# Graph layer with attention and two of eight experts: edge loads, value product and batch norm moved to other places of the program

### What is the reference?

```python
def _build_mat(rots, idx_i, idx_j, ndim):        # each edge turns two rows of a 256 x 256 matrix
    def step(mat, t):
        i, j, theta = t
        c = jnp.cos(theta); s = jnp.sin(theta)
        ri = mat[i]; rj = mat[j]
        mat = mat.at[i].set(c * ri - s * rj)
        mat = mat.at[j].set(s * ri + c * rj)
        return (mat, None)
    mat, _ = jax.lax.scan(step, jnp.eye(ndim), (idx_i, idx_j, rots))
    return mat.T

def _L0_mix_ref(feature, W_qk, b_qk, W_v, b_v, gamma, beta):
    query, key = feature @ W_qk[0] + b_qk[0], feature @ W_qk[1] + b_qk[1]
    value = feature @ W_v + b_v
    lam = softmax(key, over rows).T @ value      # 256 x 256
    bn = (lam - mean) * rsqrt(var + 1e-5) * gamma[:, None] + beta[:, None]
    return query @ bn                            # mean, var of each row of lam

xn = _layernorm(x)
x = x + xn @ _build_mat(edge_weight, src, dst) + _L0_mix_ref(xn, ...)
x = x + ffn(_layernorm(x))    # router, top 2 of 8 experts, W1 256 x 512, gelu, W2 512 x 256
```

### Which lines change?

SyncE issues the edge loads behind the second chunk of rows, instead of GpSimd, and later chunks no longer wait for them. VectorE counts the rest of the edges before its first mix step. P is turned while events are placed and scaled with the value product's result, which stands behind the last put. Batch norm's statistics and factors stand around the reading of the pairs (`own_keys`, `own_values`, `own_sums`), and ScalarE applies them. The added row is made before the loop, behind six warm-up products instead of fourteen; the base product is made transposed between the last applications, and the two summands are merged before one transpose, which ten products on the identity now precede. The lines that change, with long removed blocks cut:

```diff
         col0b = chunk(D, dt=BF16)
+        PT, base_T = [chunk(KB, D) for _ in range(2)]
+        lam = R1[:, at_both - KB * D:at_both].rearrange("p (k d) -> p k d", k=KB)
         found_at = Carve(R1)
...
                 c = 8 * i
-                if i == 2:
-                    sp.wait_ge(S["edges"], 96)
                 sp.dma_start(x_all[:, c:c + 8, :], xg_src[:, c:c + 8, :]).then_inc(S[f"xld{i}"], 16)
...
             load_half(1)
-            for i in range(1, FULL // 8):
+            load_x(1)
+            for dstt, s in ((hi_raw.bitcast(I32), src), (hj_raw.bitcast(I32), dst), (h_theta, edge_weight)):
+                sp.dma_start(dstt, s[0:HP * HL].rearrange("(p l) -> p l", p=HP)).then_inc(S["edges_h"], 16)
+            for dstt, s in ((i_raw, src), (j_raw, dst), (theta, edge_weight)):
+                for into, out_of in zip(parts_of(dstt), parts_of(s.rearrange("(p l) -> p l", p=EP))):
+                    sp.dma_start(into, out_of).then_inc(S["edges"], 16)
+            for i in range(2, FULL // 8):
                 load_x(i)
...
                 link(nc.gpsimd.memset(padd[:, c:c + 1], -1.0))
-            for dstt, s in ((hi_raw.bitcast(I32), src), (hj_raw.bitcast(I32), dst), (h_theta, edge_weight)):
-                nc.gpsimd.dma_start(dstt, s[0:HP * HL].rearrange("(p l) -> p l", p=HP)).then_inc(S["edges_h"], 16)
-            for dstt, s in ((i_raw, src), (j_raw, dst), (theta, edge_weight)):
-                for into, out_of in zip(parts_of(dstt), parts_of(s.rearrange("(p l) -> p l", p=EP))):
-                    nc.gpsimd.dma_start(into, out_of).then_inc(S["edges"], 16)
             pool.wait_ge(S["consts"], 1)
...
                 nc.scalar.activation(onehot[:, c % RING, :], onehot[:, c % RING, :], ACT.Relu, bias=1.0, scale=-1.0).then_inc(S["onehot_ok"], 1)
+            def turned_back(into, done):
+                act.wait_ge(S["pe"], done)
+                nc.scalar.activation(into, TB.rearrange("p (a b) -> p a b", a=KB), ACT.Copy).then_inc(S["act"], 1)
             for c in range(NCH):
...
                     onehot_rows(c, c + 1 - c // 4)
+                if c == 9:
+                    turned_back(PT, P_TURNED)
                 if c == 24:
...
             pair_angles(1)
+            turned_back(wqT, WQ_TURNED)
+            table_of(ACT.Sqrt)
+            act.wait_ge(S["lamstats_ok"], 1)
+            nc.scalar.activation(small[:, 4:6], mvl[:, :, 1], ACT.Sqrt, bias=eps).then_inc(S["act"], 1)
+            act.wait_ge(S["lamstats_ok"], 2)
+            for kb in range(KB):
+                last = nc.scalar.activation(bn[:, kb, :], lam[:, kb, :], ACT.Identity, bias=small[:, 10 + kb:11 + kb], scale=small[:, 8 + kb:9 + kb])
+            last.then_inc(S["bn_ok"], 1)
...
             apply_v(n, 1)
-            act.wait_ge(S["lamstats_ok"], 1)
-            nc.scalar.activation(small[:, 4:6], small[:, 6:8], ACT.Sqrt, bias=eps).then_inc(S["act"], 1)
+            act.wait_ge(S["pe"], BASE)
+            nc.scalar.activation(base_T, bank[1].rearrange("p (a b) -> p a b", a=KB), ACT.Copy).then_inc(S["comb_moved"], 1)
             apply_v(n, 2)
-            act.wait_ge(S["pe"], 5)
-            nc.scalar.activation(comb[:, :, 0:D], bank[0].rearrange("p (a b) -> p a b", a=KB), ACT.Copy).then_inc(S["comb_moved"], 1)
+            table_of(ACT.Sqrt)
...
             row_stats("xld1", 8, 16).then_inc(S["xstats_ok"], 1)
+            count_rest()
             mix_step(0)
             scales(3)
-            count_rest()
             count_head()
...
                 TS(n_groups_i[:, :], bad[0:1, 8:9], float(RAWS), 1.0, ALU.mult, ALU.add).then_inc(S["ngroups"], 1)
-                for h, gs in enumerate(HALVES):
-                    m, at = len(gs), slice(gs[0], gs[-1] + 1)
...
-                    tl(nc.vector.tensor_reduce(ab[:, at, :], got[:, 0:m], AX_X, ALU.add))
+                dve.wait_ge(S["pe"], VALUES)
+                for kb in range(KB):
+                    last = STT(lam[:, kb, :], bank[5][:, kb * D:(kb + 1) * D], rsum[:, kb:kb + 1], bvB[:, :], ALU.mult, ALU.add)
+                tl(last)
+                for kb in range(KB):
+                    last = nc.vector.bn_stats(lamstats[:, kb, :], lam[:, kb, :])
+                tl(last)
+                for kb in range(KB):
+                    last = nc.vector.bn_aggr(mvl[:, kb, :], lamstats[:, kb, :])
+                last.then_inc(S["lamstats_ok"], 1)
+                def of_half(h):
+                    m, at = len(HALVES[h]), slice(HALVES[h][0], HALVES[h][-1] + 1)
+                    return m, at, bank[2 + h][:, 0:3 * HS * m].rearrange("p (g w k) -> p g w k", g=m, w=3)
+                def own_keys(h):
+                    m, at, u = of_half(h)
+                    return TT(eqk[:, 0:m], u[:, :, 2, :], slotkey[:, at].rearrange("p (g a) -> p g a", a=1).broadcast_to([P, m, HS]), ALU.is_equal)
+                def own_values(h):
+                    m, at, u = of_half(h)
+                    return TT(got[:, 0:m], u[:, :, 0:2, :], eqk[:, 0:m].rearrange("p g (a k) -> p g a k", a=1).broadcast_to([P, m, 2, HS]), ALU.mult)
+                def own_sums(h):
+                    m, at, u = of_half(h)
+                    return nc.vector.tensor_reduce(ab[:, at, :], got[:, 0:m], AX_X, ALU.add)
+                bn_scale, bn_shift = small[:, 8:10], small[:, 10:12]
+                dve.wait_ge(S["edge_pe"], U_A)
+                tl(own_keys(0))
+                tl(own_values(0))
+                tl(own_sums(0))
+                dve.wait_ge(S["act"], LAM_ROOTS)
+                nc.vector.reciprocal(bn_scale, small[:, 4:6])
+                dve.wait_ge(S["edge_pe"], U_B)
+                tl(own_keys(1))
+                TT(bn_scale, bn_scale, bng_c[:, :], ALU.mult)
+                tl(own_values(1))
+                STT(bn_shift, mvl[:, :, 0], -1.0, bn_scale, ALU.mult, ALU.mult)
+                tl(own_sums(1))
+                TT(bn_shift, bn_shift, bnb_c[:, :], ALU.add).then_inc(S["lamstats_ok"], 1)
                 dve.sem_inc(S["pair_dve"], 1)
...
             last.then_inc(S["M_ready"], 1)
+            dve.wait_ge(S["wload"], 16 * 10)
+            for kb in range(KB):
+                last = TS(wrg[:, kb, :], wr_s[:, kb, :], gam_c[:, kb:kb + 1], None, ALU.mult)
+            last.then_inc(S["wrg_ok"], 1)
             dve.wait_ge(S["xn_ready"], NG12 + 1)
...
             weighted_sum(NG12)
+            nc.vector.reciprocal(rsum[:, :], gsum[:, :, QS - 1])
             nc.vector.tensor_copy(rows16, t_of)
...
                 first_guess(k1)
-            link = own
-            dve.wait_ge(S["wload"], 16 * 10)
...
-            dve.sem_inc(S["pn_ok"], 1)
             pl = own
             pl(nc.vector.memset(comb[:, :, AVG:DC], 0.0))
-            pl(nc.vector.memset(addparts[:, :], 0.0))
-            dve.wait_ge(S["pe"], 2)
...
-            dve.wait_ge(S["pe"], 3)
+            nc.vector.memset(addparts[:, :], 0.0)
+            nc.vector.memset(addrow[:, D + NX:DC], 0.0)
+            dve.wait_ge(S["pe"], ROW_ADDED)
+            nc.vector.tensor_copy(add_c[:, :], misc[:, AT_ADD:AT_ADD + KB])
+            TT(brB[:, :], misc[:, AT_SUMS + NX:AT_SUMS + 2 * NX], brB[:, :], ALU.add)
+            nc.vector.tensor_copy(addrow[:, 0:D], misc[:, P:P + D])
             for kb in range(KB):
-                last = TT(lam[:, kb, :], bank[2][:, kb * D:(kb + 1) * D], bvB[:, :], ALU.add)
-            link(last)
...
-            pl(nc.vector.tensor_copy(addrow[:, 0:D], bank[2][:, 0:D]))
+                last = STT(comb[:, kb, D + NX:AVG], misc[:, AT_SUMS:AT_SUMS + NX], -1.0 / D, wrg[:, kb, :], ALU.mult, ALU.add)
+            last.then_inc(S["setup_own"], 1)
+            dve.wait_ge(S["setup_own"], 1)
             pl(nc.vector.tensor_reduce(addrow[:, AVG:AVG + 1], addrow[:, 0:D], AX_X, ALU.add))
             pl(TS(addrow[:, AVG:AVG + 1], addrow[:, AVG:AVG + 1], 1.0 / D, None, ALU.mult))
-            dve.wait_ge(S["pe"], 6)
-            nc.vector.tensor_copy(addrow[:, D:D + NX], bank[7][:, 0:NX]).then_inc(S["addrow_ok"], 1)
+            apply_m(n, 0)
+            dve.wait_ge(S["pe"], LOGIT_ADDED)
+            nc.vector.tensor_copy(addrow[:, D:D + NX], misc[:, AT_LOGITS:AT_LOGITS + NX]).then_inc(S["addrow_ok"], 1)
+            apply_m(n, 1)
+            dve.wait_ge(S["comb_moved"], 1)
+            TT(base_T[:, :, D - 1], base_T[:, :, D - 1], flush[:, 1, :], ALU.add).then_inc(S["comb_dve"], 1)
+            apply_m(n, 2)
             dve.wait_ge(S["recs_in"], n * (16 * G) + 3 * 16 * G)
...
             dve.wait_ge(S["Y_ready"], n + 1)
-            dve.wait_ge(S["pe"], 7)
-            TT(turned0, bank[1].rearrange("p (a b) -> p a b", a=KB), Mrot[:, :, :], ALU.add).then_inc(S["combT_ok"], 1)
+            dve.wait_ge(S["comb_dve"], 1)
+            dve.wait_ge(S["M_done"], n * G + (G + 1))
+            for kb in range(KB):
+                last = STT(turned0[:, kb, :], Mrot[:, kb, :], flush[:, 0, kb:kb + 1], base_T[:, kb, :], ALU.mult, ALU.add)
+            last.then_inc(S["combT_ok"], 1)
```

(141 more changed lines are left out.)

### Where does the old version spend its time?

One profiled execution on the slowest core, in us unless ns is written; L12 is line 12 of the kernel. 1 busy time (PEld: TensorE's weight loads), 2 busy tenths in 40 slices (PEclk: granted clock), 3 DMA queues, 4 the chain that ended last, 5 costly groups with the idle time before them and its releaser, 6 DMA issues.

```text
span 741.6 us, 18150 instructions
## 1 busy us (share of the span) xinstructions
PE 646.9 (87%) x4083; PEld 552.9 (75%) x4084; DVE 477.8 (64%) x1883; ACT 443.4 (60%) x1226; POOL 394.1 (53%) x541
## 2 busy tenths in 40 slices
PE   6789899754498999229999999899989999999996
PEld 5467667522487777129998999899979999999996
DVE  4996666699867688624454444444457777777775
ACT  6776566477033399616665666566656666666663
POOL 7203877145532267733776776432246665656654
PEclk7889999955599999759999999999999999999999
DMA  7830012246410267622443333322223333333332
GB/s 202 263 88 10 21 31 26 43 127 219 138 34 2 60 197 242 220 89 88 144 132 126 118 121 122 93 65 69 63 70 103 107 99 107 105 101 95 106 95 70
DMA packets 60591, 78.10 MB, mean 105 GB/s; under 512 B 15688, under 2 KB 49350, under 8 KB 60288
## 3 DMA queue, kind: packets, MB, share of 16 engines
q1 hardware_dynamic: 44989, 41.67, 20.5%
q0 software_dynamic: 14976, 35.38, 14.5%
q10 hardware_dynamic: 576, 0.54, 0.2%
HBM read 47.53 MB, written 31.53 MB: 107 GB/s over the span
## 4 chain that ended last, share of the span: by engine, by line
PE 66%; DVE 12%; issue 7%; DMA 5%; POOL 5%; ACT 2%; SPq 1%; DVEq 1%; POOLq 0%; ACTq 0%
PE banks L2679 21%; PE banks L2689 20%; PE banks L2305 6%; PE banks L2631 5%; PE banks L2284 4%; POOL send_d L900 3%; PE banks L2670 3%; DMA R<-send_d 2%; DVE R L1743 1%; DMA out_dram<-R,dest_now 1%; DMA R<-in_x_dram 1%; PE banks L2295 1%; DVE R L1758 1%; DVE R L1322 1%; PE banks L2523 1%
## 5 line engine op out<-in xcount | busy, mean ns | idle before, releaser
L2679 PE MATMUL banks<-R 128*128 128x128 f32 x1696 | 209.0, 277 | 2.6 <-ACT R L1271 2.6
L2679 PEld LDWEIGHTS banks<-R 128*128 128x128 f32 x1696 | 199.7, 193 | 3.2 <-ACT R L1271 3.1
L2689 PE MATMUL banks<-R 128*128 x848 | 200.4, 379 | 0.0
L1284 ACT ACTIVATE R<-banks,b1c 128x128 f32<-128x128 f32 x424 | 142.9, 364 | 51.4 <-PE banks L2679 51.3
L2689 PEld LDWEIGHTS banks<-R 128*128 128x128 f32 x848 | 153.1, 190 | 16.4
L1271 ACT ACTIVATE R<-banks,bet_c,gam_c 128x128 f32<-128x128 f32 x212 | 85.4, 453 | 115.0 <-PE banks L2670 112.5
L2192 DVE COPY R<-R 128x1024 f32 x106 | 74.5, 703 | 77.9 <-PE banks L2679 61.8
L900 POOL DMA_INDIRECT send_d<-R,slot_all x98 | 98.4, 1004 | 44.5 <-issue 39.1
L913 POOL DMA_INDIRECT first_d<-R,dest_now x54 | 61.2, 1134 | 91.4 <-DVE R L2197 77.7
L922 POOL DMA_INDIRECT R<-first_d,get_now x52 | 54.0, 1038 | 49.1 <-DVE get_now L2174 46.0
L913 POOL DMA_INDIRECT out_dram<-R,dest_now x52 | 63.7, 1225 | 29.6 <-issue 26.3
(11 more groups left out here) (561 smaller groups left out, 960.3 us busy)
## 6 DMA issues: line engine op xcount, KB each, us to landing
R<-send_d SPq DMA_DIRECT2D x106, 131.0 KB
R<-in_L_ffn_W_dram SPq DMA_DIRECT2D x16, 512.0 KB, 4.6
R<-in_x_dram SPq DMA_DIRECT2D x14, 512.0 KB, 5.3
R<-in_x_dram SPq DMA_DIRECT2D x5, 1024.0 KB, 11.1
send_d<-zrow SPq DMA_DIRECT2D x14, 131.0 KB, 5.2
send_d<-R,slot_all POOLq DMA_INDIRECT x98
erec_d<-R SPq DMA_DIRECT2D x1, 1400.0 KB
R<-in_L_ffn_b_dram SPq DMA_DIRECT2D x1, 1024.0 KB, 5.4
```

What stands on the lines that cost most here:

```text
L1284: last = nc.scalar.activation(hT[b][:, c, :], bank[2 + 2 * b + c // 2][:, (c % 2) * P:(c % 2 + 1) * P], ACT.Gelu, bias=b1c[:, bass.ds(e, 1 ...
L2679: last = mm(bank[2 + 2 * b + c // 2][:, (c % 2) * P:(c % 2 + 1) * P], w1c[b][:, kb, c * P:(c + 1) * P], xmT[b][:, kb * P:(kb + 1) * P], st ...
L2689: last = mm(bank[6 + b][:, 0:D], hT[b][:, c, :], w2s[:, bass.ds(e, 1), c, :].rearrange("p a h -> p (a h)"), start=(c == 0), stop=(c == H / ...
```

### How long did it take before?

| | |
|---|---|
| median of three runs | 741.78 us |
| the profiled execution, its own time | 743.47 us |
| its span | 741.6 us |
| busy: PE, DVE, ACT, POOL | 646.9, 477.8, 443.4, 394.1 us |
| granted clock of TensorE, mean | 0.926 |
| 11 to 22 us: PE busy, granted clock | 8.26 us, 0.54 |
| 188 to 201 us: PE busy, granted clock | 4.59 us, 0.50 |
| 201 to 206.5 us: PE busy, granted clock | 5.50 us, 0.59 |
| 206.5 to 224.4 us (loop): PE busy, DVE busy | 16.96, 13.63 us |
| 224.4 to 247 us (tail): PE busy, DVE busy | 18.88, 15.52 us |

### What did the forecast say?

Chains of small dependent steps, not one engine's throughput, were taken to bound all three places; tail -7.5, setup +1 and front -1 us sum to -7.5, so 734.2 us from 741.78, range 729.5 to 738.5.

### Faster or slower?

The kernel now needs 0.9% less time.

The changed kernel takes 735.46 us (median of four, 734.41 to 737.21) against 742.28 us before (four runs); the ratio is 0.991, 95% interval 0.9884 to 0.9937. Timed again it took 733.96 us against 742.82 us, ratio 0.9876 (0.9847 to 0.9906). The time forecast was 734.2 us. The profiled execution took 737.21 us, its span is 735.3 us; it is the slowest of its four.

The account below looks back on a forecast made before the run.

Parts of the forecast that it names:

- the tail: After the pairs' last group, up to the first sum: 12 to 13 us of 19.8 would remain, 7.5 us gained.
- the front: Start of the kernel: counting the remaining edges before the first mix step, in a VectorE wait, would gain 1 us.
- three applications: After the pairs' last group: three dependent applications of the rotation must stay, about 9.4 us together.
- the merge of the base product with the rotation: Behind the last application: merging with the base product, one transpose and the column sums, an estimated 3 us.
- the setup: Before the loop: the second half of the pairs' read and the loop's start would move, about 1 us lost.
- the strongest way to the other side: Loop: shortened warm-up and activation table reload cost up to 10 us against 8.5 gained, for 743 us; slower given 0.03.
- a table load inside the loop: Pairs' loop: an activation table reloaded there, part of the feared cost of up to 10 us.
- a loop at the low clock: Pairs' loop: the shortened warm-up helps leave the group at low clock, part of the feared up to 10 us.

Follow-up runs that it names:

- the front alone: Kernel before with only the changed edge loads (SyncE, later chunks not waiting) and VectorE's edge count before its first mix step: 740.53 us against 744.06, ratio 0.9941.
- the change with the front undone: Changed kernel with GpSimd issuing the edges, chunks from the third on waiting, remaining edges counted after the first mix step: 738.7 us against 744.06, ratio 0.9913.

### Why was the prediction right?

The forecast was 734.2 us (741.78 less 7.5 is nearer 734.3), the range 729.5 to 738.5, and 735.46 and 733.96 us were measured. The mechanism of the tail held; that the sum came so close is in part luck, because its terms were off in both directions. Eight profiles stand behind what follows: the kernel before, the change twice, the front alone, the change with the front undone, with the row put back behind the last application and with eight spare stores, and the kernel before without value product and batch norm.

**Main cause: what stood behind the last application.** The time fell by 6.8 us in one timing and 8.9 in another, and 4.7 us of it lie in one gap: from the end of the pairs' last application to the first sum of all rows took 8.6 us before and 3.9 after. Before, the products that read batch norm's result, the router's added logits and GpSimd's split of the added row (4.4 us, 242.55 to 246.91) stood there in a row. With only the added row, its logits and its split put back behind the last application the gap was 8.0 us again. With the front of the change undone it stayed short, and the kernel took 738.7 us against 744.06. Leaving value product and batch norm out of the old kernel altogether did not shorten this gap at all (8.6 us) and brought the first sum only 1.7 us closer to the pairs' setup. So value product and batch norm had to move for the row to be early, but their own work was hardly on the path.

**The tail, forecast at 7.5 us gained.** Of the 19.8 us from the step ahead of the last group's applications to the first sum, the forecast kept three applications at 9.4 us and 3 us for the merge of the base product with the rotation. The applications took 9.55 us (224.91 to 234.46). The merge took 3.9: ten products on the identity last 2.23 us, the operand of the transpose behind them is ready at 236.34 us and the products end at 236.69, so they cost about 0.3 us. Ahead of the first application TensorE waits 0.6 us for ScalarE's move of the turned rows, which an activation table delays. So the stretch took 14.1 us (224.31 to 238.37) and 5.7 were gained. From the warm-up to the first sum the chain went from 46.0 us (201.03 to 247.00) to 39.9 (198.49 to 238.37), so 6.1 us were gained; together with the setup's forecast loss of 1 us the forecast for this stretch was 6.5.

**The setup, forecast at 1 us lost.** From the last put of an event to the product that swaps the pairs' factors the profiles show 12.4 us before and 12.7 after, 11.9 to 12.4 in the three with the old setup and 12.3 to 12.8 in the five with the changed one: 0.3 to 0.4 us lost. The six warm-up products and the added row end 5.3 us behind the warm-up's start where fourteen products alone took 5.43. The statistics ran where VectorE had waited 1.8 us for the products that read the pairs.

**The table, named as the strongest way to the other side.** The forecast feared a table load inside the loop and a loop at the low clock. The load is there: ScalarE loads the sine's table inside the loop, because the square root's was loaded ahead of it. ScalarE after, start and duration:

```profile
222.47 0.20 ACT L1059 ACTIVATE R<-R 128x3 f32<-128x3 f32 x1
222.68 1.28 ACT L1060 ACT_TABLE_LOAD   x1
223.98 0.21 ACT L1060 ACTIVATE R<-R 128x3 f32<-128x3 f32 x1
```

It takes 1.28 us between the two activations, not more, and of it TensorE's wait of 0.6 us reaches the chain. The Trainium skill, "ScalarE: Activation LUTs", section "What ACT_TABLE_LOAD costs", gives 1283 ns for a load of any set, which the row agrees with, and a drain on top, which the rows around it do not show.

The other half of that fear, a loop at the low clock behind the shorter warm-up, did not come in this pair: from 206.5 to 224.4 us the granted clock was 1.00 before and after. It did come for a few us in two later profiles, that of the unaltered change run again and the one with eight spare stores. There the six warm-up products ran at full clock (12 instructions in 1.58 us instead of 2.91), and the loop's first 4 to 5 us were granted 0.65 to 0.68. From the last put to the last application these took 49.3 and 49.4 us against 48.9, so that the price was about 0.5 us and not 10.

**The front, forecast at 1 us gained: too small.** The forecast reasoned that TensorE's weighing product waits for ScalarE as long as for VectorE (2.7 and 2.6 us), so that VectorE's saved count is worth little. These are two different products: the first of a full group, at 35.21 us, waited for VectorE, the second, at 48.33 us, for ScalarE. The front alone took 740.53 us against 744.06, a ratio of 0.9941 (0.9919 to 0.9964), and the last put came at 181.7 to 185.3 us in the five profiles with the new front and at 186.4 to 188.0 in the three with the old one: means 183.7 and 187.4, 3.7 us apart.

The waits gave about what was forecast. The second chunk of x came earlier: with GpSimd's edge loads beside it VectorE's statistics of that chunk started at 17.0 to 20.5 us, without them at 13.1 to 15.3 us, and ScalarE's wait of 2.96 us for them is gone in the trace after. But this lead was lost again at once, because VectorE now waits for the edges and counts them where the next group needs it. ScalarE after:

```profile
25.08 0.21 ACT L1033 ACTIVATE R<-dm 128x2 f32<-128x2 f32 x1 [2.00 <-DVE ebias L1380]
```

TensorE's step behind it (L2314, 3.9 us of waiting instead of 1.3) starts at 26.68 us, against 26.43 before and 26.43 with the front alone. What is left is the first weighing product's wait: with the front alone it waited 1.1 us for ScalarE instead of 2.6 for VectorE, and the lead was 1.5 us there and 1.2 at the third (58.92 and 60.15 us).

The rest goes with TensorE's clock, which fell on other products in each profile. With the front alone 1.7 us more came where the fifth product ran at full clock (3.69 us at 80.59 us, 5.38 at 81.78 before). In the pair of before and after the first full product starts no earlier (35.21 and 35.49 us), because the key products ahead of it ran partly at half clock after; the same group after, and before:

```profile
28.44 5.54 PE L2303 MATMUL banks<-R 128*128 128x512 f32 x8
```

```profile
27.36 3.60 PE L2284 MATMUL banks<-R 128*128 128x512 f32 x8
```

The lead of 2.9 us (57.24 and 60.15 us at the third product) then comes from the first two, which ran partly at half clock before (5.20 and 5.41 us) and at full clock after (3.70 and 3.72), though the granted clock over 22 to 60 us was 0.91 in both. That part is not the change's doing alone: the unaltered change ran the second one in 3.72 us in one profile and in 5.41 in another, behind the same idle time of 2.7 us. How much of the 3.7 us is the change's own and how much the clock's, no run separates. The Trainium skill, "TensorE: Matmul & The Clock Gate", section "What's actually happening", says of the slow products at the start of a kernel that their number varies from run to run. The profiles here agree for later ones: none, one or two of the first two full products were slow.

**Not forecast: 2 us given back by the experts.** From the first turn to the last the expert stage took 397.9 us before and 400.5 after, with the front alone 397.5, and 399.4 to 400.8 in all five profiles with the changed setup and tail. 1.5 to 1.8 us of it are one tile, the sixth: 3.73 us in the three profiles with the old tail, one of them with other data, 5.2 to 5.5 in the five with the new one, where VectorE stands still for 2.7 to 3.0 us without any wait that the profile shows, ahead of the copy of w1 that TensorE needs. In two of the five the first product of another tile, the fortieth, ran at half clock and took 1.6 us more. Moving VectorE's program by eight instructions did not remove the long tile; what causes it is open.

The errors cancelled. In the means of the profiles the front came out 2.7 us better than forecast (3.7 instead of 1). Leaving aside the kernel with the row put back and the one without value product and batch norm, the stretch from the last put to the first sum came out 1.2 us worse (58.9 to 53.6 us, so 5.3 instead of 6.5), and the experts took back 2.0 us (397.7 to 399.7). That leaves 7.0 us, where 7.5 were forecast and 6.8 and 8.9 were measured.

### What carries over to other kernels?

To see what a move is worth, look at what stands behind the last step that cannot move. Work between dependent steps was nearly free here (1.7 us for value product and batch norm); a chain of small results behind them (a row, its logits, a split of 4.4 us on GpSimd) cost its full length, and it was worth 4 to 5 us to have it ready earlier. Compare stages by intervals between milestones and over several profiles: absolute times in this kernel's first 60 us differ by 3 us between runs of one kernel.

### What did the runs show of the hardware?

Loads on one engine's queue held back the loads on another's: with the edges on GpSimd's queue (three profiles) the second chunk of x came 2 to 7 us later than with the edges behind it on SyncE's (five), though then the edges themselves came last (at 17.7 to 20.1 us in the runs with the new front, and VectorE waited 0.9 to 1.6 us for them).

The clock need not fall behind the same idle time. TensorE stood idle for 2.7 us ahead of the second full weighing product in before and in the change; the product then took 5.41 us in one and 3.72 in the other, granted 0.87 of 2.4 GHz over 35 to 60 us in before and 1.00 in the change. In the stretch ahead, 22 to 35 us, it was the other way round, 0.99 and 0.74.
